# Two elementwise updates at the end of a graph stage, moved from GpSimd to VectorE and ScalarE in pieces

## What was changed

The two GpSimd instructions go. ScalarE takes one off `xn`, two windows at a time, in steps 109 to 113; VectorE adds beta to `xs`, two windows at a time, in steps 119 to 123. Both wait for all ten pieces at the end of the stage.

```diff
                 gather_group(nc, G, xl_tab, srcI, gathered, s)
-            nc.gpsimd.tensor_tensor(xs[:, :, :], xs[:, :, :], bg[:, 2, :].unsqueeze(1).broadcast_to([P, NW, D]), ALU.add
-                                    ).then_inc(folded, 1)
-            nc.gpsimd.tensor_scalar(xn[:, :, :], xn[:, :, :], -1.0, None, ALU.add).then_inc(folded, 1)
-            g.wait_ge(folded, 2)
...
+            def lower(i):
+
+                nc.scalar.activation(xn[:, 2 * i:2 * i + 2, :], xn[:, 2 * i:2 * i + 2, :], ACT.Copy, bias=-1.0).then_inc(folded, 1)
+
             for s in range(STEPS + LAG):
                 b, k = s // GPB - 1, s % GPB
+                if 0 <= s - STEPS - 1 < NW // 2:
+                    lower(s - STEPS - 1)
...
+            act.wait_ge(folded, NW)
...
+            def add_beta(i):
+
+                V.tensor_tensor(xs[:, 2 * i:2 * i + 2, :], xs[:, 2 * i:2 * i + 2, :], bg[:, 2, :].unsqueeze(1).broadcast_to([P, 2, D]),
+                                ALU.add).then_inc(folded, 1)
...
                 if 1 <= s <= STEPS:
                     score(s - 1)
+                if 0 <= s - STEPS - GPB - LEAD < NW // 2:
+                    add_beta(s - STEPS - GPB - LEAD)
+            dve.wait_ge(folded, NW)
             dve.wait_ge(agged, STEPS)
```

## The program it belongs to

```python
x = x + gatv2(layernorm(x), edges)          # 1250 nodes, 256 wide, 4 heads, 40000 edges sorted by dst
x = x + moe(layernorm(x))                   # 64 experts, top 2, hidden 512

# gatv2:
e = leaky_relu(xl[src] + xr[dst]); score = einsum(e, att)
alpha = softmax of score over the edges of each dst
agg = segment_sum(alpha * xl[src], dst)
h = elu(agg + bias) + x
return (h - mean(h)) * rsqrt(var(h) + eps) * gamma + beta
```

## The kernel as it stood

| | |
|---|---|
| median of 3 runs | 797.36 us (796.78 to 803.41) |
| profiled execution | 799.83 us, span 798.0 us |
| graph stage ends, routing starts | 540 us |
| TensorE in 485 to 490 us | busy 5.00 of 5.00 us, clock 1.00 |
| TensorE in 495 to 500 us | busy 0.00 of 5.00 us, clock 0.50 |
| TensorE in 500 to 505 us | busy 4.31 of 5.00 us, clock 0.50 |
| TensorE in 525 to 530 us | busy 4.18 of 5.00 us, clock 1.00 |
| ScalarE copy of 128x512 (L1759) | 585 ns mean |

### Profiler output for the unedited kernel

How to read it: one execution, slowest core, us unless ns; L and a number is a source line. 1 busy time by engine, 2 the same in 40 slices (tenths; PEclk the granted TensorE clock), 3 DMA queues, 4 the chain that set the end, 5 groups by cost and what they waited for, 6 DMA issues and landing times. The chain is left out here.

```text
span 798.0 us, 14131 instructions
## 1 busy us (share of the span) xinstructions
PE 686.9 (86%) x4133; PEld 480.8 (60%) x4133; DVE 571.2 (72%) x1351; ACT 353.6 (44%) x1236; POOL 428.8 (54%) x407
## 2 busy tenths in 40 slices
PE   3958798999999999989999996896555999999980
PEld 2835456777777777767887774573442555555540
DVE  5679679979888988878988989957863433333324
ACT  0424455666666666656666664554221111121110
POOL 1467777777778777777777779003450111111110
PEclk9979999999999999999999999896556999999995
DMA  5455946455464545454646451008996799999986
GB/s 133 93 143 170 226 115 173 119 153 151 126 171 122 158 120 155 126 158 126 163 118 162 118 155 45 0 1 228 412 404 212 269 367 369 368 363 367 373 321 207
DMA packets 75002, 154.81 MB, mean 194 GB/s; under 512 B 25581, under 2 KB 38333, under 8 KB 74896
## 3 DMA queue, kind: packets, MB, share of 16 engines
q1 hardware_dynamic: 55168, 101.98, 38.2%
q0 software_dynamic: 18384, 51.06, 23.3%
q10 hardware_dynamic: 1376, 0.85, 0.5%
HBM read 138.76 MB, written 15.39 MB: 193 GB/s over the span
## 5 line engine op out<-in xcount | busy, mean ns | idle before, releaser
L129 POOL DMA_INDIRECT G<-xl_tab,srcI x324 | 348.9, 1077 | 107.9 <-issue 96.3
L698 PE MATMUL psE<-G,ident 128*128 128x264 f32 x648 | 200.8, 392 | 9.6 <-DMA G<-xl_tab,srcI 9.6
L785 ACT ACTIVATE L<-psE 128x264 f32<-128x264 f32 x324 | 126.4, 390 | 183.2 <-PE psE L698 182.4
L709 PE MATMUL agg<-msg,M 128*128 128x256 f32 x648 | 187.0, 388 | 2.8 <-DVE agg L876 1.6
L695 PE MATMUL psE<-xr,MT 128*128 x972 | 166.5, 280 | 0.0
L807 ACT ACTIVATE msg<-G,A 128x64 f32<-128x64 f32 x432 | 135.9, 353 | 1.5 <-PE agg L709 1.2
L709 PEld LDWEIGHTS agg<-msg,M 128*128 128x128 f32 x648 | 119.0, 192 | 23.5 <-issue 6.4
L849 DVE TENSOR_TENSOR L<-L,attb 128x792 f32<-128x792 f32 x108 | 105.2, 974 | 27.2 <-ACT M L786 27.0
L1553 POOL DMA_INDIRECT yk_d<-Y,row x33 | 31.7, 960 | 148.5 <-DVE Y L1699 142.1
L698 PEld LDWEIGHTS psE<-G,ident 128*128 128x128 f32 x648 | 99.8, 193 | 16.7 <-DMA G<-xl_tab,srcI 12.2
L695 PEld LDWEIGHTS psE<-xr,MT 128*128 128x128 bf16 x972 | 83.9, 99 | 42.1 <-issue 2.2
(11 more groups left out here) (287 smaller groups left out, 732.7 us busy)
## 6 DMA issues: line engine op xcount, KB each, us to landing
w<-in_L_ffn_W SPq DMA_DIRECT2D x120, 512.0 KB, 14.7
relb<-rel_d SPq DMA_DIRECT2D x36, 288.0 KB, 3.8
G<-xl_tab,srcI POOLq DMA_INDIRECT x324, 3.2
tabs<-tab_d SPq DMA_DIRECT2D x48, 98.2 KB
X<-xs_d SPq DMA_DIRECT2D x66, 64.5 KB, 12.0
xn<-in_L_ffn_W SPq DMA_DIRECT2D x6, 512.0 KB, 14.2
h_in<-in_L_ffn_W SPq DMA_DIRECT2D x6, 512.0 KB, 15.3
xs_d<-zslot SPq DMA_DIRECT2D x8, 322.5 KB, 5.7
```

Source lines behind the costliest of these rows:

```text
L129: nc.gpsimd.indirect_dma_start(out=G[:, g % RG, u * DX:(u + 1) * DX], out_offset=None, in_=xl_tab, in_offset=bass.IndirectOffsetOnAxis(ap= ...
L698: nc.tensor.matmul(psE[:, e, 0:DX], ident[:, :], G[:, s % RG, u * DX:(u + 1) * DX], start=False, stop=True).then_inc(expanded, 1)
L709: last = nc.tensor.matmul(agg[:, bass.ds(w * D, D)], M[:, s % RM, u * P:(u + 1) * P], msg[:, s % RA, u * D:(u + 1) * D], start=False, stop ...
L785: nc.scalar.activation(L[s % RL][:, u * DX:(u + 1) * DX], psE[:, e, 0:DX], ACT.Relu)
```

## Expected

The prediction took the bound late in the graph stage to pass from TensorE to a stalled VectorE. It summed 797.4 - 11.6 (stall) + 0.5 (pieces) = 786.3 us and predicted 786.2 us, range 783.8 to 789.0.

## On the chip

Run time went down by 1.8%.

The changed kernel takes 785.44 us (median of 10 runs, 781.91 to 788.28), the kernel before 800.16 us in its 10 runs beside it (796.78 to 803.41). The ratio is 0.9818, 95% interval 0.979 to 0.9845: 12.4 to 16.8 us less. The profiled execution took 791.09 us, longer than any of the ten timed runs, with a span of 789.3 us.

What follows compares the result with a forecast made beforehand.

Steps and rivals of the forecast that it cites:

- The main cause: Softmax of block 10, end of graph stage: GpSimd's two long instructions shut VectorE out of memory, its pair taking 12.37 us.
- The size of the stall: VectorE's softmax pair in block 10: the path gets back 12.37 - 0.73 = 11.6 us.
- the same sum: On TensorE, 9.45 us idle and an estimated 2.2 us of half-clock matmuls are the 11.6 us again, not a second gain.
- The cost of the pieces: Five VectorE pieces, about 0.69 us each, and five ScalarE pieces, about 0.59 each: most of 6.4 us hides, 0.5 charged.
- keeps its length: After the graph stage, routing and experts start earlier as a whole with their length unchanged.
- The total: Whole kernel: 786.2 us predicted, range 783.8 to 789.0; chance of faster by over 1% 0.91.

## Afterwards

### Why the prediction was right in direction and cause, and where it was off

**The main cause, shown.** Two GpSimd instructions, 5.61 and 6.72 us long, held a single VectorE instruction of 0.35 us for 11.98 us, and the softmax weights that TensorE needed next came 11.7 us late. Without them the stretch from the last but one block's carried sums to the start of routing fell from 55.75 to 43.94 us, 11.8 us. A kernel that does neither update has 43.88 us; one that leaves only the first on GpSimd 49.04, only the second 50.91. GpSimd itself was off the critical path, idle for 41.31 us behind its work; its cost was what it did to VectorE.

The Trainium skill (SBUF — State Buffer, section "SBUF: two separate sides") says that GpSimd and VectorE share a pair of ports under "an exclusive lock, not a bandwidth split", taken by whoever starts first, and that VectorE needs it in a 2-port mode, or with two operands in SBUF, then only against GpSimd work that reads, and that it is kept for the whole instruction. The runs agree on who excludes whom: two-operand instructions were held by GpSimd's updates (11.98 us in place of 0.35) and not by a memset (0.73 us the pair, and 0.98 for a 128x792 one), a tensor-by-scalar one was held by the memset (1.50 us in place of 0.29), and a GpSimd piece was held by VectorE (2.31 us in place of 1.49). Whether that tensor-by-scalar instruction ran in such a mode no trace shows. On who starts first and on the whole instruction the records agree less well: the held VectorE instruction began at 486.11 us, 0.41 before GpSimd's first, and ended at 498.09, 0.72 before the end of the second.

**The size of the stall: right in its sum, by luck in its parts.** The prediction put the whole stall, 12.37 - 0.73 = 11.6 us, on the path, and called TensorE's 9.45 us of idle time and some 2.2 us at half clock the same sum. The stall itself had that length: counted from the carried sums, where the stretch begins, the weights were ready after 16.26 us before and after 4.56 us in the changed kernel, 11.7 us apart. But they are not the same sum. TensorE had work queued that covered the first 2.1 us of the stall (in the changed kernel the weights are ready at 489.71 us and their transposes start at 491.85), so that 9.45 us of idle time were left; and the clock was a cost of its own. From the start of the transposes to the drain's first aggregations TensorE took 5.10 us before (500.69 to 505.79) and 2.83 after (491.85 to 494.68), so the clock cost 2.27 us; 9.45 + 2.27 = 11.7 of the measured 11.8. The prediction left out what the queue covers, and the clock's cost happened to make it good. With one GpSimd instruction left the parts can be read again: with beta left there the weights came 5.5 us late, and idle time and clock cost 3.23 + 1.76 = 5.0 of 5.1 us; with the other left they came 6.1 us late, and 3.88 + 2.87 = 6.8 of 7.0.

**The cost of the pieces: over-sized.** The prediction charged 0.5 us for ten pieces that mostly hide, and this term was too large. In the stretch they cost 0.06 us, by the kernel that does neither update, which is no more than a trace resolves: four of ScalarE's five (0.61 to 0.63 us each) lie in idle time before the exponential, which shrinks from 3.77 to 1.69 us, the fifth behind it, and VectorE's five (0.68 us each) between weightings that had to wait for TensorE anyway.

**That what follows starts earlier and "keeps its length": not to be seen in single executions.** The parts that the change does not touch varied from 481.3 to 489.8 us ahead of the stretch and from 256.2 to 260.2 us behind it. The first part goes, roughly, with TensorE's waits for gathered rows over the whole span: 7.0 us where it took 481.31, 9.6 at 484.38, 11.5 at 485.15, 13.1 at 489.80, though also 9.6 at 486.77.

**The total: inside the range, the gain under-sized.** 785.44 us lies within 783.8 to 789.0, and 0.8 us from the forecast of 786.2, which is luck: the forecast took 11.1 us off a median of three runs, 797.36, and later medians of the kernel before were 800.16, 800.28 and 800.97, so that a base 2.8 us too low made up for a gain too small. By the medians the change gains 14.7 us, and 13.1 when it was run a second time; the kernel with no updates gained 12.5. By the ratios these are 14.6, 15.7 and 10.6, the last less than the stage alone gives. The stage accounts for 11.8, and the ratio 0.985 that this gives lies just above both intervals of the changed kernel (to 0.9845 and 0.9848) and inside that of the kernel without updates (0.9816 to 0.9918). The rest, 1 to 4 us, was placed nowhere: in the profiled executions the untouched parts were longer in the changed kernel (745.4 and 746.0 us together) than before (742.3), but both of its profiled executions were longer than the median of its runs (791.09 and 791.62 against 785.44 and 787.83). That the rest is scatter is likely by the spread of these parts, and not shown.

### What to carry to other kernels

A GpSimd instruction that nobody waits for can still cost time on the critical path, by holding VectorE up: look for a VectorE instruction that is many times longer than its siblings of the same line and form, and at what GpSimd runs beside it. The profile books such time as VectorE busy. Move the work to where the other engines idle, in pieces short enough to fit between two dependent instructions; if it must stay on GpSimd, pieces with a wait between them let VectorE in once per piece, which here gave back 4.8 of 11.8 us. Do not take the length of a stall for its price: work queued on the engine that waits covers its start (here 2.1 us), and a clock that falls adds to its end (here 1.8 to 2.9 us).

### What the runs showed of the hardware that was not expected

- Two long GpSimd instructions back to back held one VectorE instruction through both (11.98 us); it got no turn at the boundary. With the work in pieces and a wait on a semaphore between them, 0.09 us of gap, it got a turn after each.
- A memset on GpSimd (2.26 us) left two-operand VectorE instructions alone and held a tensor-by-scalar one of four elements per partition (1.50 us in place of 0.29) until it ended.
- TensorE's granted clock fell to the lower level, 0.50, after it had idled 3.23 us with one GpSimd instruction left, and cost 1.76 us more once it worked again; after 2.14 us of idle time, with the ten pieces on GpSimd, it went on at 1.00, and after another 3.07 us, later in the same run, it fell to 0.50.
